# New order strings for the five engines in the first stage of a transformer layer

**Trace summary.** One profiled execution on the slowest core, in us unless ns is written; L12 is line 12 of the kernel. 1 busy time (PEld: TensorE's weight loads), 2 busy tenths in 40 slices (PEclk: granted clock), 3 DMA queues, 4 the chain that ended last, 5 costly groups with the idle time before them and its releaser, 6 DMA issues.

```text
span 889.6 us, 13356 instructions; the slowest of 8 cores (882.2 to 889.6 us)
## 1 busy us (share of the span) xinstructions
PE 742.1 (83%) x4833; PEld 421.6 (47%) x4852; DVE 661.9 (74%) x977; ACT 409.1 (46%) x662; POOL 81.4 (9%) x129
## 2 busy tenths in 40 slices
PE   0006579784788879898998999999999999999998
PEld 0002234331333333333585768486684866848645
DVE  0556676677598988888699989779597795975841
ACT  0318879663876546866663425052250522504200
POOL 5001111011110000111100000010000100001010
PEclk9999899895675758999999999999999999999999
DMA  8998989879965496798797213042140421303041
GB/s 199 222 253 225 255 218 228 194 216 165 270 127 164 156 222 200 235 273 214 234 244 243 72 24 82 15 72 49 24 78 17 72 48 24 59 14 48 1 86 57
DMA packets 60448, 124.59 MB, mean 140 GB/s; under 512 B 22488, under 2 KB 29024, under 8 KB 56288
## 3 DMA queue, kind: packets, MB, share of 16 engines
q0 software_dynamic: 22384, 54.80, 30.9%
q1 hardware_dynamic: 38000, 68.94, 25.5%
HBM read 112.45 MB, written 25.17 MB: 155 GB/s over the span
## 4 chain that ended last, share of the span: by engine, by line
PE 62%; DVE 12%; DMA 11%; issue 6%; ACT 4%; SPq 3%; DVEq 0%; ACTq 0%
PE psX L874 11%; PE psY L874 11%; PE psOT L847 11%; PE psS L847 6%; PE psV L847 6%; DMA wst<-wfc_in 5%; DMA gat<-gat 5%; PE psY L689 3%; SPq L452 3%; PE psX L645 2%; DVE nmf L1076 2%; PE psY L847 1%; PE psX L820 1%; DVE wfcT L1046 1%; DVE uq L1046 1%
## 5 line engine op out<-in xcount | busy, mean ns | idle before, releaser
L874 PE MATMUL psX<-wpT,hq 128*128 128x512 bf16 x448 | 136.9, 381 | 3.1 <-DVE hq L1194 3.1
L874 PE MATMUL psY<-wpT,hq 128*128 128x512 bf16 x448 | 136.9, 381 | 0.0
L1158 DVE TENSOR_REDUCE hpart<-h 128x256 f32<-128x1024 f32 x56 | 108.0, 1929 | 7.8 <-ACT h L1427 6.9
L1427 ACT ACTIVATE h<-psV,bfc 128x256 f32<-128x256 f32 x56 | 26.5, 473 | 189.1 <-PE psV L847 168.0
L847 PE MATMUL psOT<-xqT,wfcT 128*128 128x256 bf16 x896 | 107.0, 273 | 0.0
L847 PEld LDWEIGHTS psOT<-xqT,wfcT 128*128 128x128 bf16 x896 | 87.6, 98 | 10.2
L645 PE MATMUL psX<-lnb,pats 128*32 128x512 bf16 x38 | 13.2, 473 | 83.7 <-ACT lnb L1298 83.7
L1193 DVE TENSOR_TENSOR hq<-h,hM 128x1024 bf16<-128x1024 f32 x64 | 78.0, 1218 | 1.8 <-DVE hM L1175 1.8
L1427 ACT ACTIVATE h<-psOT,bfc 128x256 f32<-128x256 f32 x112 | 52.8, 473 | 38.5 <-PE psOT L847 38.5
L874 PEld LDWEIGHTS psX<-wpT,hq 128*128 128x128 bf16 x448 | 44.0, 98 | 55.2 <-issue 4.4
L874 PEld LDWEIGHTS psY<-wpT,hq 128*128 128x128 bf16 x448 | 44.0, 98 | 53.3 <-issue 1.1
(11 more groups left out here) (169 smaller groups left out, 1261.1 us busy)
## 6 DMA issues: line engine op xcount, KB each, us to landing
wst<-wfc_in SPq DMA_DIRECT2D x16, 1024.0 KB, 7.8
wst<-wpj_in SPq DMA_DIRECT2D x16, 1024.0 KB, 9.2
xs<-xoth POOLq DMA_DIRECT2D x24, 512.0 KB, 8.0
xr<-xown POOLq DMA_DIRECT2D x16, 512.0 KB, 6.7
wpq_scr<-uq SPq DMA_DIRECT2D x16, 512.0 KB, 8.0
xt<-y SPq DMA_DIRECT2D x16, 512.0 KB, 3.6
wpT<-wpq_scr SPq DMA_DIRECT2D x16, 512.0 KB, 6.2
y<-ob POOLq DMA_DIRECT2D x28, 256.0 KB, 5.3
```

The costliest lines, as they stand in the source:

```text
L874: return E.matmul(ps.rearrange("p (c n) -> p c n", n=64), hq[(8 * g + e // 4) % 12][:, e % 4, 128 * u:128 * u + 128], wpT[:, 8 * hf:8 * hf ...
L1158: E.tensor_reduce(out=dst, in_=h_of(g)[:, 4 * c:4 * c + 4, :].rearrange("p e t -> p t e"), axis=AXX, op=ALU.max, apply_absolute_value=True ...
L1427: E.activation(out=h[:, e, :], in_=fbank[e % 4][:, 0:256], func=ACT.Gelu, bias=bfc[:, e:e + 1])._wait_ge(s_fc1, NE * of + e + 1).then_inc( ...
```

**Starting point.**

| what | us |
|---|---|
| median of 3 runs | 895.21 (893.39 to 897.47) |
| profiled execution, span of its slowest core | 889.6 |
| TensorE matmuls busy | 742.1 (83%) |
| VectorE busy | 661.9 (74%) |
| ScalarE busy | 409.1 (46%) |

**Task.**

```python
summary = (end_sum - prev_sum) / lengths          # means of 64 rows of layernorm(x), 128 per sequence
q = x @ Wq + bq; k = summary @ Wk + bk; v = summary @ Wv + bv       # 16 heads of 64
scores = where(ends <= positions, q @ k.T / 8, -inf)
x = x + softmax(scores) @ v @ Wo + bo             # x in q and summary is layernorm(x)
# block_quant: blocks of 32 share an exponent, 3 bits of mantissa
h = gelu(block_quant(layernorm(x)) @ block_quant(w_fc).T + b_fc)     # 4096 wide
y = x + block_quant(h) @ block_quant(w_proj).T + b_proj
```

**Modification.** Only the five strings differ. Each holds the same number of each letter; the chains, their instructions, waits and buffers are as before.

```diff
--- before.py
+++ after.py
@@ -119,32 +119,32 @@
 
 ORDERS = {
     "sync": (
-        "JJJJmuuuumuuuPuuPumuPuuumuuuuuPuPuumuuuuumuuPPPuumuuuuuPuuPuPmmumumumPunPPPPumnnmumnnPPmnPnPPPnP"
-        "P"
+        "JJmJJuuumuuuuuumuuuumuuuuuuuuPPPumPPuuumuuuuPuPmuuuuuuPPPuPPuuPPPPmmuPPPPPmPPumunmuuPmnnmunnmmnn"
+        "n"
     ),
     "gpsimd": (
-        "gWWWfWWWgfWgWWWWfWWfgWfPgfgPffPgffWPWgPfPWfPWgffPgffPggkgkgPggqggggppgPgPPgPPgxPkkPxpkPzpPpPzzPP"
-        "PppzpzpPPpPzzPpzzPpppPzzzPPPpppp"
+        "WggWWWWWfgWWWffgfPWWWfffggfffgfPWfgggfffPfWWWWWkPgggPPPggPPPgqPgPPPPgggggggxkpPpkkkxppPPpzzzPPpz"
+        "pppPPPzzppzppzPzzpPzzPPPPPPPpppp"
     ),
     "tensor": (
-        "oooooogooqqgqqqqoqoogoogoqooqqooqoqqqgoqqoooogqqqgooooqqqgogoooqqqkqqgqgqqkgkqkqkkgkgxxyxgkkgyky"
-        "kxyykxykykkyxygxkkykgxygkykkgykxgkyykxkggkykgkyxkykykxyykkyyxkyykxkyxykkxkykykyxykkyykxppyxypyxy"
-        "pyyxpxyypxypyxyypyxyppyxpyxyyppyyxpyxypypxypxyppypyyxppypyyppAApApApppAppAAAAAAAAAAAAAAAAAAAAAAA"
+        "oggoooooooqqqqqqqgooooogoqooqqqgoooqqqooogoqoqqqqqoogqoqqoooggooqqqqgqgkkqkqqkqgkkkxxyggkkgyyxxy"
+        "ykkyyxkxkkyykgygykkkgggkxkkkxkyykkkkxyyggkyxkkyygygxkyyyxkkykxykyyxxkyxkkkkkyyxkyykkxyyyxyppyypy"
+        "xxypppxyypyxyxypyyypxypypxypypyxppyxpyyxpyypxyppxyxpyyppyyypAppAAppppAppAAAAAAAAAAAAAAAAAAAAAAAA"
         "AAAA"
     ),
     "vector": (
-        "macammaammummucmuummuuucmummaaaumuamumacemameamuuaaameuumucuueamacamcaumcaammuumumaecaeamcaammae"
-        "ecaaumumaacmcumumaameuaaueacmuaumeeaacucaacuaaukamamemecaaamcakmmumuumeueauuaecaaauacamucacaecae"
-        "emmcmamuauumkmcmmmuukmkukmmccemkcamkamekkcaeuukcmmuucummakuummmuuukekmcykcuykmkmakmammyaaycemkak"
-        "acckumuaucuekamcamcyuckamkemcackueamuckukaeckyamukcmemkueckyamacmkeukummmyukukkuuukuymkmkmummkuy"
-        "ukykkmyummmkmuukukmykkykmkmykmmmkmmuuuuumuuuyuypuuypummmuuyupmmmuuyupupyupyumuupympmuymppznypnnn"
-        "mymnpuypmuuumupuypumnupunpynpnnuypmpypupmyupupuumnupnnuupnnppuppuppAnnnznnAuAAAAAAAAAzAAAA"
+        "ammmuauamuummmmmmmmmucuuuuucaaacummcmaaaaauuaeeucaueeaamaamummmammmmcucmuauuuccmmmuaaeeaamaeemuu"
+        "ammcuauuammaaaaaucaacmeemuaaamceemuumcauuamaaaaamacmmecckkumcamaaaeuauauueaemucccaemmumeaucaacaa"
+        "mmecuuammmkmmukuucaummcmkcccaeekaaaumeukkcckummmmkmkkuumkcemummuuuuymuykakmaceayamckkmmcckcmmuyu"
+        "caaeeukkkcaacmkuukckammaeeacymumcukaumkakcemckamkamckykuemkumyuackckumkmyuukumueeuumkymukkmmmyuu"
+        "kummkymmmkykuukkkukykmmkkkmyymmkmmmuuumyuuuuyyuuupummumppuyumpmyuuumuppyuuuyuppmmuyuzymppnnmymmu"
+        "pppmyunnunyppuummyppuuuuynnnnppmnyumyuppynmppnuuzunpppnpznuppuupuuuppnAAAnnnAnuAAAAAAAAAAA"
     ),
     "scalar": (
-        "vbbvvvbdvdbbbfbbfddhfhfhhvrrrrbbvbvrddfbfbrddrhvfhfhdbrdhbfbrrfrbrddrvrhfhfrrhdhvbdrffrrbhddbkhr"
-        "frfddbrdhbhbrrvbrddbdddrrrvbvbrdrbdbvdrbdbbdrdvxydxvydkkbxbyyxyvybbyxybbddyxdydbvbbbddxdkbdkxbyb"
-        "ddvyydbxddbyydbvddyxxvyyykkyxyyyxvyyxxyvvyyxyyyyvxkyyxxyyvyxyzxvyyyxzyxyvyxyyzxzyyvzxyynzyxyxyyv"
-        "yxxyynzyxyzzzyvxyyyyzAznAzAzAzzzzAAzAnAAAAAAAAAAAAAAAAAAAAAAAAA"
+        "vbbvbvvbbbbdddffvbdvffhhhhrvrrddbbrrvffhddbbfhvrhbrfddhrrffrbddbrrffbhvhrbbrrvrhhdrdrffbrhddbrrd"
+        "fbfrrdhhvhrddbbrrbbdddrrbvkdbbvrrdbbrdvdbbdrvdxdxddykvxyyykyyxbbxyvbbbddybxyddbbvddddbbkkbyyvbbb"
+        "xdddydbbvxdyyyyddxvdyyxxyykykvxyyyxxyxvyyyvvxyyyxykxyyyxyyyxvyxyvxyyyyxxvzzyyzyxzzyynxvyzvyyxyxy"
+        "yyxxyyznzxvyyyzxyyzyzzAnzzAzAzzAznAAzAAAAAAAAAAAAAAAAAAAAAAAAAA"
     ),
 }
 
```

**Outcome.** New time over old: 1.0083, so slower.

The kernel after takes 902.75 us (median of 4 runs, 899.77 to 903.69) against 894.3 us of the kernel before beside it: ratio 1.0083, with a 95% interval of 1.0057 to 1.0110. It is slower by 0.83%, some 7.5 us (the two medians lie 8.45 us apart), where 882 us was forecast. The ratios here are over undisturbed executions alone, the medians over all.

A forecast was written before the change was run, and what follows sets the result against it. Stage A has no single limit: transfers fill it to about 240 us, then they have room and TensorE is slow. Half of 13 us, and as much again behind 240 us: 895 - 13 = 882 us, between 863 and 905.

The forecast's parts named there:

- The first normalised tile 13 us earlier: Start of stage A: TensorE's first wait falls about 13 us, 8.7 us of store and some 4 us of ScalarE work and dispatch.
- the second and third weight loads some 20 us later: Start of stage A: these loads now start behind the first gather, some 20 us later, set against the gain.
- Half of the early gain at the end: Transfers of 40 to 240 us are nearly full, so about half the 13 us arrives: 6 to 7 us.
- as much again from the free transfers: Behind 240 us: earlier other-row work lets transfers use the room there, gaining another 6 to 7 us.
- The reading that the transfers fill the time up to 240 us: Stage A up to about 240 us: transfers the limit, share 0.94 from 40 us and 0.99 from 200 us.
- The way to a slower end that was named: Late weight blocks reach the first feed-forward block late and TensorE's low clock lasts 20 us longer: 908 us; slower, chance 0.29.

The follow-up runs named there:

- the one edit aimed at it: New strings with VectorE's steps of 315 to 345 us reordered, a rounding step and three maxima put between the fourth key product's maxima: 909.94 us, ratio 1.0172.
- four splices: New strings to 240 us then old: 1.0008; old to 240 us then new: 1.0150; new to 335 us then old: 1.0031; old to 335 us then new: 1.0018.
- the five kernels that had them: The kernels with the new order behind 335 us, unchanged: first output projection block to 32nd feed-forward block takes 123.2 to 123.7 us.

**Why the prediction was wrong.**

**The main cause.** The forecast was 882 us, the kernel takes 902.75 us, and the new order loses behind 240 us: with the new strings up to 240 us and the old order behind, the kernel took 895.46 us (ratio to the kernel before 1.0008). About 5 us are lost by the start of the first output projection block (347.1 us, against 341.9 in that splice), and about 4 us from there to the 32nd feed-forward block (123.2 us, against 119.2 before the change). The second part has a cause that the runs show: at 360 to 375 us the orders of TensorE and ScalarE cross, so that TensorE pauses twice, for 2.26 and 1.67 us, and behind each pause runs at half its clock for 3.4 us (core 5). With the crossing steps exchanged, and two steps of VectorE moved forward with them, this stretch took 119.8 us and the ratio fell from 1.0083 to 1.0060. A third place costs time early: on SyncE the first gather stands ahead of the loads of weight jobs 1 and 2, which wait on nothing and start 24 us later for it (30.27 against 6.36 us). With these loads put back ahead of the gather the ratio was 1.0037, and with both edits 0.9999 (895.61 us, interval 0.9979 to 1.0019). The two edits thus remove the whole loss, the earlier loads by a lead that pays for what is lost between 240 and 345 us.

**The first normalised tile 13 us earlier: the step that failed first.** The prediction took the store of a projection block (8.71 us) and some 4 us behind it off the path to the first normalised tile (lnb), and held all else ahead of it as it was. The store did leave the chain, but the first lnb came only 2.1 us earlier (median over the cores 70.2 against 72.3 us). The term was too large: ScalarE had stood idle only 6.66 us for the store. And another wait took its place. ScalarE's new string has a reciprocal deviation of the next two tiles (the third "d") ahead of the first lnb, and VectorE's new string has the mean and variance that this step needs (L943) behind the wait for the second gather, so ScalarE stands idle 4.88 us. A row of the kernel before (core 2), then three of the kernel after (core 5):

```profile
66.12 1.91 ACT L1332 ACTIVATE uq<-wst 128x2048 bf16<-128x2048 bf16 x1 [6.66 <-DMA wpq_scr<-uq]
```

```profile
67.18 0.42 DVE L984 TENSOR_TENSOR gat<-gat 128x512 bf16<-128x512 bf16 x1 [1.26 <-DMA gat<-gat]
...
67.98 0.20 DVE L943 BATCH_NORM_AGGREGATE mva<-bns 128x2 f32<-128x12 f32 x1
...
68.22 0.30 ACT L1286 ACTIVATE rsa<-mva,epsc 128x4 f32<-128x4 f32 x1 [4.88 <-DVE mva L943]
```

The prediction itself named a price, the second and third weight loads some 20 us later, and gave it no term: the second and third magnitudes on ScalarE came some 16 us later (44.2 and 49.2 us against 28.7 and 32.8). With the two loads put first, the first lnb came at 67.6 us and ScalarE still waited 5.76 us for VectorE (core 5), so the 13 us were too large even then.

**Half of the early gain at the end, and as much again from the free transfers.** This failed in sign. The new strings up to 240 us with the old order behind take 895.46 us (ratio 1.0008): there was no net gain at 240 us to pass on, though single steps were 4.6 us ahead. With the old strings up to 240 us and the new order behind, the kernel takes 909.29 us (1.0150). The transfers did use room behind 240 us: their share between 240 and 280 us rose from 0.62 to 0.74 (mean of the cores). But that made up for what they had not moved before (52.1 MB by 240 us against 53.7), and no time came of it. The reading that the transfers fill the time up to 240 us left two stretches out: from 120 to 160 and from 160 to 200 us the share before was 0.84 and 0.83.

**TensorE's order taken as given.** The prediction counted loads and stores at the start and did not put the strings of two engines side by side later on. On ScalarE a reciprocal that waits for TensorE stands ahead of the exponent that TensorE needs next. Eight matmuls of the output projection took 3.54 us behind the pause and 1.90 us with these steps exchanged and the loads first. The granted clock was 0.83 between 360 and 380 us on core 5 after the change, against 1.00 before and 1.00 with both edits:

```profile
360.00:380.00 20.00, 16.07 (x68) 4.82 (x65) 17.64 (x27) 12.37 (x19) 2.66 (x5) 0.83 0.76 258
```

```profile
360.00:380.00 20.00, 18.09 (x89) 6.14 (x88) 18.23 (x29) 18.38 (x27) 2.67 (x5) 1.00 0.82 279
```

(First the kernel after, then the kernel with both edits; busy us of TensorE, weight loads, VectorE, ScalarE and GpSimd, granted clock, transfer share, GB/s.) The 0.83 is a mix of the two levels, 1.2 and 2.4 GHz. The Trainium skill, page "TensorE: Matmul & The Clock Gate", section "What's actually happening", names the same two, as an idle and a busy state of the engine. The traces agree: 3.54 us is 1.9 times 1.90 us.

**The way to a slower end that was named.** The prediction's way to 908 us was that the low clock of the middle lasts 20 us longer behind late weight blocks. The side of this risk was right, the mechanism was not; that 902.75 us lies inside the stated range of 863 to 905 is luck. The last gather did come later (430.9 against 419.6 us, median over the cores; four gathers stand behind the last pace step, not five), but TensorE waited for no weight block: its longest wait between 385 and 470 us was 1.1 us, for an exponent (cores 1, 2, 3 and 5). Between 240 and 345 us TensorE stood at half clock for 76.3 us against 74.2 (mean of the cores). The clock that cost time was a new fall at 366 to 389 us, in a stretch that had run almost wholly at full clock.

**What stays open.** The cause of what is lost between 240 and 345 us is not shown. By the ratios this is 0.23% of the 0.75% that the new order loses behind 240 us; by the start of the first output projection block it is about 5 us. VectorE is idle there for longer (busy 15.97 of 25 us between 315 and 340 us on core 5, 19.58 before), but the one edit aimed at it met an 8.3 us wait of its own and took 909.94 us, so that VectorE's idle time is the cause was seen and not shown. With both edits the kernel is level because the earlier loads pay for this part with a lead, not because it is mended. Whether ScalarE's or VectorE's exchanged steps end the pauses at 360 to 375 us was not tested apart.

**What to carry to other kernels.**

When engines take their work in fixed orders, lay the strings of each pair of engines side by side and look for crossings: A waits for a step of B that stands behind a step of B which waits for A. The Trainium skill, page "PSUM — Partial Sum Buffer", section "Engine vs sequencer instructions", says that the queues of ScalarE, VectorE and GpSimd are strictly first in, first out. The trace agrees: two squares of 1.1 us on ScalarE held a reciprocal and with it TensorE. An issue that waits on nothing does not belong behind one that waits: moving two such loads ahead of a gather was worth 4 us of 900 by the ratios, and that lead stayed to the end.

Cut a long order at a time and splice it with the other one before explaining it: four splices told here which third of the strings lost, and that a stretch of order is only as good as the state it starts from (the same new end cost 0.75% on its own beginning and 1.50% on the old one).

**What the runs showed of the hardware.**

The pauses that go with a fall of the clock are short. With a pause of 2.26 us, and on all cores but one a further one of 1.0 to 2.4 us, 3 to 7 us behind it, the granted clock fell to half on every one of the 40 cores of the five kernels that had them, on 38 of them for 6.8 us in all, on two for 3.4 us. A pause of that length alone does not settle it: one core of the kernel before paused for 2.2 us at 365 us, and one of the kernel with the new strings to 240 us for 2.3 us at 363 us, and both kept the full clock. Single pauses of 2.5 to 3.0 us, on four cores of the kernels with the new strings up to 240 or 335 us, went with a fall.

A third granted clock, 0.81, stands in two of the traces: with the old strings up to 335 us, and with the exchange of 360 to 375 us alone, cores 0 and 1 had it for spells between 174 and 316 us (on core 0 of the first the mean from 175 to 190 us is 0.81), the other six cores at no time.
